# Weight maxima and integers of a quantised FFN, made under the second attention: a whole weight at a time, or single blocks, two per tile

## The chip, the cores and the metric

One core of one Trainium2 chip. Engines: TensorE (PE in the profile; its weight loads are PEld), VectorE (DVE), ScalarE (ACT), GpSimd (POOL) and SyncE (SP), which issues DMAs. Each engine runs its own program in order; they meet through semaphores only. The metric is the time of one execution in microseconds (us); lower is better.

## The reference

Two blocks over `x` (4 x 1024 x 256, so 32 tiles of 128 rows), each a cross-attention to a 77-row context and an FFN, with a layer norm ahead of each. The change is in the preparation of the last FFN, whose weights are quantised row by row:

```python
def _weight_fake_quant(w):
    scale = jnp.max(jnp.abs(w), axis=1, keepdims=True) / QMAX
    return jnp.clip(_ste_round(w / scale), -QMAX - 1.0, QMAX) * scale
xq = _act_fake_quant(x, clip_x[0])
gate = jnp.einsum('bsh,ih->bsi', xq, _weight_fake_quant(w_gate))      # w_gate, w_up: 704 x 256
up = jnp.einsum('bsh,ih->bsi', xq, _weight_fake_quant(w_up))
h = _act_fake_quant(jax.nn.silu(gate) * up, clip_down[0])
return jnp.einsum('bsi,hi->bsh', h, _weight_fake_quant(w_down))       # w_down: 256 x 704
```

## The kernel before, in words

The kernel is written engine by engine, with the order of each engine's program set by hand. It goes through the first attention and first FFN (`steps1`), the second attention (`steps3`, 32 tiles and a few steps to drain), and the second FFN. The change is in `steps3`. One call of `step3(s)` on each engine writes that engine's part of step s:

- PE (`step3` under `block.tensor`): three mask matmuls and 18 score matmuls of tile s (in three groups q = 0, 1, 2 of 5, 5 and 6 heads, one PSUM bank each), then 30 matmuls of probabilities by values of tile s - 2: 20 with the high half of the probabilities (f16), 10 with the low half. They need the transposed tiles `xT3` (scores), `aT` high and `aT` low.
- DVE: adds the attention output of tile s - 3 to x (`tile(j)`, line 1430), takes the maxima of the three score groups (`largest`, line 1379; q = 0 first), makes the low half of the normalised x of tile s + 1 (`low_of_x`, line 1358), two layer-norm statistics and their moments (lines 1206, 1211), two small scalings (lines 1451, 1456), subtracts the maxima (`shift(1)`, `shift(2)`, line 1389), sums the exponentials (line 1397), takes the maximum of the normalised tile (line 1469) and at the end the reciprocals of the sums (line 1405).
- ACT: scales the reciprocals of tile s - 1 (line 984), scales the first maxima (line 953), takes the exponentials of group 0 head by head (line 959), rounds the probabilities of tile s - 1 to f16 (`high`, line 979), takes the exponentials of groups 1 and 2 (`exps`, line 968), and makes three normalised tiles (lines 1000, 1005, 1011).
- POOL: multiplies the probabilities of tile s - 1 by the reciprocals (line 723), the power for the layer norms (line 750 and two small ones), and the low half of the probabilities (`low`, line 732).
- SP: transposes by DMA, in this order: normalised x of tile s + 1 (line 590), `aT` high (line 599) and `aT` low (line 604) of tile s - 1.

Under this, the three FFN weights, already in SBUF as f32 (`gq`, `uq`, `dq`), go through a chain that the second FFN needs: on DVE the largest absolute value of each row, `scale = max / 127` and `winv = 1 / scale` (`row_scales(k)`, k = 0 gate, 1 up, 2 down); on ACT the product with `winv`, written as int8 (`integer_weights(k)`); on POOL a DMA that widens int8 to bf16 (`wq8` to `wb`, line 765); on SP a DMA transpose of the whole weight (line 630). The gate and up weights have NI = 6 blocks of 256 values in a partition, the down weight NC = 2 blocks of 704. `row_scales` stands at the start of steps 3, 5 and 7, `integer_weights` at the end of steps 4, 6 and 8, the widening DMA at the end of steps 5, 7 and 9, the transpose at the end of steps 6, 8 and 10. There is one `winv` for all three weights, so `row_scales(k)` waits with its reciprocal until ACT has used the factors of weight k - 1:

```python
wait(dve, n0["w_integers"], k)
v.reciprocal(winv[:, 0:chunks], scale[:, :]).then_inc(ws, 1)
```

At the start of step 9, DVE spreads the down weight's scales (`spread_scales`, line 1353).

Of the kernel before, what the change touches and what calls it, by code (L numbers as in the profile page):

```python
# [5 lines left out]
P = 128  # L6
# [6 lines left out]
ALU = mybir.AluOpType  # L13
ACT = mybir.ActivationFunctionType
AX = mybir.AxisListType
# [17 lines left out]
def two_block_kernel(nc, x, ctx_in, keep_mask, add_mask, Wq0, bq0, Wk0, bk0, Wv0, bv0, Wo0, bo0,  # L33
# [4 lines left out]
    NC = D // P  # L38
# [9 lines left out]
    I = w_gate.shape[0]  # L48
    NI = -(-I // P)
    IR = I - (NI - 1) * P  # L50
# [28 lines left out]
    with ExitStack() as ctx:  # L79
# [56 lines left out]
        def col(name, n=1):  # L136
            cols[name] = small[:, at[0]:at[0] + n]
            at[0] += n
            return cols[name]
# [27 lines left out]
        sux = col("sux", NI)  # L167
        hmx = col("hmx", NI * NG)
        hmr = col("hmr")
        winv = col("winv", NI)  # L170
        table = col("table")
        hma = col("hma")
        shs = col("shs")
# [90 lines left out]
        gq = arena[:, o:o + NI * D].rearrange("p (m n) -> p m n", m=NI)  # L264
        o += NI * D
        uq = arena[:, o:o + NI * D].rearrange("p (m n) -> p m n", m=NI)
        o += NI * D
        dq = arena[:, o:o + NC * I].rearrange("p (m n) -> p m n", m=NC)
# [8 lines left out]
        wq8 = []  # L277
# [74 lines left out]
        def wait(eng, s, v):  # L352

            if not isinstance(v, int) or v > 0:
                eng.wait_ge(s, v)
# [53 lines left out]
        for k, bank in enumerate((2, 5, 6, 1)):  # L409
            q = 2 * k  # L410
# [21 lines left out]
        ADDMASK_STEPS = 9  # L432
        MASK_ROWS = len(HG) * MR
        full = NI - 1

        FIRST1, LAST1 = -2, NT + 2

# [23 lines left out]
        def vw_landed(j):  # L461

            return n1[f"vw_landed_{j % RING}"], 32 * (j // RING + 1)

        def all_vw_landed(eng):
            for j in range(NJ - RING, NJ):
                eng.wait_ge(*vw_landed(j))
# [9 lines left out]
        def is_tile(t):  # L477
            return 0 <= t < NT

        def landed(name, t):  # L480

            return n3[f"{name}_{t % 2}"], 16 * (t // 2 + 1)
# [45 lines left out]
        def _(sp):  # L528
# [20 lines left out]
            s = n0["w_ffn0_loaded"]  # L549
# [5 lines left out]
            s = n0["small_loaded"]  # L555
# [24 lines left out]
            s = n0["w_ffn1_loaded"]  # L580
# [12 lines left out]
            def step3(s):  # L593
                n, i = n3, s - 1

                def transpose_high():
                    sp.wait_ge(n["P16_high"], 2 * i + 2)
                    wait(sp, n["attn3_out"], i - 1)
                    sp.dma_start_transpose(aT[i % 2][:, 0:NJ, :], P16[i % 2][:, 0, :]).then_inc(landed("aT_high", i)[0], 16)

                def transpose_low():
                    sp.wait_ge(n["P16_ready"], 2 * i + 2)
                    wait(sp, n["attn3_out"], i - 1)
                    sp.dma_start_transpose(aT[i % 2][:, NJ:2 * NJ, :], P16[i % 2][:, 1, :])\  # L604
                        .then_inc(landed("aT_low", i)[0], 16)

                def transpose_last(l, part):
                    j0, j1 = LAST_CHUNKS[part]
                    if l:
                        sp.wait_ge(n["last_lows"], part + 1)  # L610
                    else:
                        sp.wait_ge(n["P16_high"], 2 * i + part + 1)
                    wait(sp, n["attn3_out"], i - 1)
                    sp.dma_start_transpose(aT[i % 2][:, l * NJ + j0:l * NJ + j1, :], P16[i % 2][:, l, j0 * P:j1 * P])\  # L614
                        .then_inc(last_landed(("high", "low")[l], part)[0], 16)

                if is_tile(s + 1) and s != 0:
                    transpose_x(s)
                if is_tile(i) and i < NT - 1:
                    transpose_high()  # L620
                    transpose_low()
                if i == NT - 1:
                    for part in range(2):
                        transpose_last(0, part)
                    for part in range(2):
                        transpose_last(1, part)
                k = (s - 6) // 2
                if s % 2 == 0 and 0 <= k < 3:
                    sp.wait_ge(n0[f"w_widened_{k}"], 16)
                    sp.dma_start_transpose((wgT, wuT, wdT)[k].rearrange("p a n -> p (a n)")  # L630
                                           .rearrange("p (a n) -> p a n", n=P), wb[k])\
                        .then_inc(n0[f"w_transposed_{k}"], 16)
# [30 lines left out]
        def _(pool):  # L663
# [53 lines left out]
            def step3(s):  # L717
                n, i, j = n3, s - 1, s - 3
# [40 lines left out]
                if is_tile(i) and i < NT - 1:  # L759
                    low(0)  # L760
                    low(1)
                k = (s - 5) // 2
                if s % 2 == 1 and 0 <= k < 3:
                    pool.wait_ge(n0["w_integers"], k + 1)
                    nc.gpsimd.dma_start(wb[k], wq8[k]).then_inc(n0[f"w_widened_{k}"], 16)

# [43 lines left out]
        def _(act):  # L810
# [115 lines left out]
                    for i, c in enumerate((clipx, clipd)):  # L926
                        nc.scalar.activation(scr[:, i:i + 1], c, ACT.Exp, scale=-1.0).then_inc(n0["sigmoid_exps"], 1)

            def integer_weights(k):

                act.wait_ge(n0["w_scale_steps"], 3 * k + 3)
                if k < 2:
                    q = wq8[k].rearrange("p (c m n) -> p c m n", c=NC, m=NI)
                    for m in range(NI):
                        last = nc.scalar.activation(q[:, :, m, :], (gq, uq)[k][:, m, :].rearrange("p (c n) -> p c n", c=NC),
                                                    ACT.Copy, scale=winv[:, m:m + 1])
                else:
                    act.wait_ge(n0["w_rows_zeroed"], 3)
                    q = wq8[k].rearrange("p (m c n) -> p m c n", m=NI, c=NC)
                    for c in range(NC):  # L940
                        nc.scalar.activation(q[:, 0:full, c, :], dq[:, c, 0:full * P].rearrange("p (m n) -> p m n", m=full),
                                             ACT.Copy, scale=winv[:, c:c + 1])
                        last = nc.scalar.activation(q[:, full, c, 0:IR], dq[:, c, full * P:I], ACT.Copy,
                                                    scale=winv[:, c:c + 1])
                last.then_inc(n0["w_integers"], 1)

            def step3(s):
                n, i, j = n3, s - 1, s - 3
# [32 lines left out]
                if is_tile(i) and i < NT - 1:  # L981
                    act.wait_ge(n["rec3_ready"], i + 1)
                    wait(act, n["probs3_ready"], 2 * i)
                    nc.scalar.activation(rec3s, rec3, ACT.Copy, scale=PROB_SCALE).then_inc(n["rec3_scaled"], 1)  # L984
                if is_tile(s):
                    exps_by_head()
                if i == NT - 1:
# [18 lines left out]
                if is_tile(j):  # L1006
                    act.wait_ge(n["ln4_shift"], j + 1)
                    if j == LATE:
# [1 line left out]
                            act.wait_ge(n0[f"w_transposed_{k}"], 16)  # L1010
                    nc.scalar.activation(xn4[:, j, :], tile(j), ACT.Identity, scale=rs34[:, 1:2], bias=nm4)\
                        .then_inc(n["xn4_ready"], 1)
                if s == 4:
                    all_vw_landed(act)
                if s in (4, 6, 8):
                    integer_weights((s - 4) // 2)

            steps1(step, {NT: lambda: step3(-2), NT + 1: lambda: step3(-1)})

# [51 lines left out]
        def _(dve):  # L1071
            v = nc.vector
# [262 lines left out]
            wz = n0["w_rows_zeroed"]  # L1335
            weights = ((gq, NI, sg), (uq, NI, su), (dq, NC, sd))

            def row_scales(k):
                raw_w, chunks, scale = weights[k]
                ws = n0["w_scale_steps"]  # L1340
                v.tensor_reduce(scale[:, :], raw_w, AX.X, ALU.max, apply_absolute_value=True).then_inc(ws, 1)
                dve.wait_ge(ws, 3 * k + 1)
                v.tensor_scalar(scale[:, :], scale[:, :], TINY, 1.0 / QMAX, ALU.max, ALU.mult).then_inc(ws, 1)
                dve.wait_ge(ws, 3 * k + 2)

                wait(dve, n0["w_integers"], k)
                v.reciprocal(winv[:, 0:chunks], scale[:, :]).then_inc(ws, 1)

            def spread_scales():

                dve.wait_ge(n0["w_integers"], 2)
                for c in range(NC):
                    v.tensor_copy(sdB[:, c, :], sd[:, c:c + 1].to_broadcast([P, P])).then_inc(n0["sd_spread"], 1)
# [6 lines left out]
            def step3(s):  # L1360
                n, j = n3, s - 3
# [4 lines left out]
                if s == 5:  # L1366
                    all_vw_landed(dve)
                    v.memset(wq8[2].rearrange("p (m c n) -> p m c n", m=NI, c=NC)[:, full, :, IR:P], 0.0).then_inc(wz, 1)
                if s in (3, 5, 7):
                    row_scales((s - 3) // 2)  # L1370
                if s == 9:
                    spread_scales()

                def largest(q):
                    h0, nh = HG[q]
# [77 lines left out]
                if is_tile(j):  # L1453
                    dve.wait_ge(n["ln4_moments"], j + 1)
                    wait(dve, n["rstd34_ready"], s + 2)
                    v.tensor_scalar(ve34[:, 1:2], mv4[:, 1:2], EPS, None, ALU.add).then_inc(n["ln4_var_eps"], 1)  # L1456
                if s == NT:
                    last_part(0, True)
                    last_part(1, True)
# [7 lines left out]
                if is_tile(s - 4):  # L1467
                    dve.wait_ge(n["xn4_ready"], s - 3)
                    v.tensor_reduce(amax[:, s - 4:s - 3], xn4[:, s - 4, :], AX.X, ALU.max,
                                    apply_absolute_value=True).then_inc(n["absmax_ready"], 1)  # L1470
# [21 lines left out]

            dve.wait_ge(n1["x_after_ffn0"], NT)
            steps3(step3)


            n = n4
# [458 lines left out]
```

## Time and profile before

| what | value |
|---|---|
| median of three runs | 551.45 us (551.06 to 552.51) |
| profiled execution, its own time | 552.02 us |
| span of the profiled execution | 550.2 us |
| PE busy | 494.8 us (90%) |
| DVE busy | 466.5 us (85%) |
| ACT busy | 379.9 us (69%) |
| POOL busy | 346.1 us (63%) |

The shares are means over the whole program. In the second attention (from some 209 to 452 us of the span) a tile takes as long as the slowest of several rings, so the views that matter here are those of single tiles: how long each one lasts on PE, and what PE, DVE and ACT wait for in it. In the timeline, "[0.98 <-ACT xn L935]" behind a row says that the engine was idle for 0.98 us just before, and that ACT's line 935 ended it; a tile name stands without its buffer number.

### The profile page before, as it was taken

The page shows a single profiled execution, that of the slowest core. Times are in us where ns is not written, and L with a number is a line of the kernel's source. Part 1 is how long each engine was busy: PE and PEld are TensorE (multiplying, and loading weights), DVE is VectorE, ACT ScalarE, POOL GpSimd, SP SyncE. Part 2 cuts the span into 40 slices and gives each one's busy share as a digit, 9 for nine tenths or more (in the row PEclk, how much of TensorE's full clock was granted, in tenths as well). Part 3 has the DMA queues.
Part 4 walks back from the last instruction along what each step waited for, and adds up shares of the span by engine and source line. Part 5 has one row for each costly group of instructions (what it writes and reads, how often), then busy time and mean ns, then how long its engine had stood idle before and what let it go on. Part 6 is the DMA issues. An engine that isn't in the chain of part 4 may idle for free. (4 is left out here: it accounts for less than half of the span.)

```text
span 550.2 us, 11176 instructions
## 1 busy us (share of the span) xinstructions
PE 494.8 (90%) x3192; PEld 343.9 (62%) x3192; DVE 466.5 (85%) x1364; ACT 379.9 (69%) x1058; POOL 346.1 (63%) x459
## 2 busy tenths in 40 slices
PE   6988999999999987998898999999999856998395
PEld 5776777778777763565565666666666543333283
DVE  2888888999999977889897989989989746999775
ACT  2353545555655656798897888888888715999490
POOL 1123544565555543879788988998989832999230
PEclk9999999999999998899999999999999996999789
DMA  7950012022042065555878675665666642341398
GB/s 254 353 182 2 14 27 40 1 40 40 2 77 39 8 191 106 106 113 116 156 159 137 114 116 106 116 118 113 117 114 116 93 87 56 79 97 39 127 328 281
DMA packets 153263, 60.25 MB, mean 110 GB/s; under 512 B 136021, under 2 KB 148979, under 8 KB 153203
## 3 DMA queue, kind: packets, MB, share of 16 engines
q1 hardware_dynamic: 149295, 50.46, 43.0%
q0 software_dynamic: 3600, 8.91, 4.7%
q8 instruction: 26, 0.43, 0.3%
q10 hardware_dynamic: 308, 0.18, 0.2%
q14 instruction: 34, 0.28, 0.2%
HBM read 13.00 MB, written 4.19 MB: 31 GB/s over the span
## 5 line engine op out<-in xcount | busy, mean ns | idle before, releaser
L1623 PE MATMUL bank<-arena,work 128*128 128x256 f16 (+2 forms) x1536 | 216.5, 299 | 17.7 <-DMA work<-work 16.2
L1623 PEld LDWEIGHTS bank<-arena,work 128*128 128x128 f16 x1536 | 147.3, 98 | 84.5 <-issue 14.5
L1623 PE MATMUL bank<-work 128*128 128x128 f32 (+3 forms) x704 | 124.2, 324 | 2.0 <-POOL work L691 2.0
L1623 PEld LDWEIGHTS bank<-work 128*128 128x128 f32 (+1 forms) x704 | 99.0, 191 | 10.1 <-POOL work L691 3.4
L723 POOL TENSOR_TENSOR work<-work,small 128x770 f32<-128x770 f32 (+1 forms) x63 | 76.2, 1230 | 17.8 <-ACT small L984 17.4
L732 POOL TENSOR_TENSOR work<-work 128x770 f16<-128x770 f32 (+1 forms) x62 | 82.8, 1357 | 6.3 <-ACT work L979 6.1
L959 ACT ACTIVATE work<-bank,small 128x77 f32<-128x77 f32 x160 | 64.1, 413 | 1.1
L1379 DVE TENSOR_REDUCE small<-bank 128x5 f32<-128x385 f32 (+1 forms) x96 | 55.3, 577 | 9.5 <-PE bank L1623 9.3
L1206 DVE BATCH_NORM_STATS2 small<-x_sb 128x6 f32<-128x256 f32 x128 | 51.1, 417 | 1.2 <-DMA x_sb<-in_x 0.5
L979 ACT ACTIVATE work<-work 128x770 f16<-128x770 f32 (+1 forms) x64 | 46.0, 719 | 2.2 <-DVE work L1419 1.4
L1389 DVE TENSOR_TENSOR work<-bank,small 128x385 f32<-128x385 f32 x64 | 38.3, 598 | 6.4
L715 POOL TENSOR_TENSOR x_sb<-x_sb,sdrow 128x256 f32<-128x256 f32 x32 | 23.3, 728 | 31.6 <-DVE sdrow L1266 31.6
L968 ACT ACTIVATE work<-work,small 128x385 f32<-128x385 f32 x64 | 41.5, 649 | 0.5 <-DVE work L1389 0.4
L1397 DVE TENSOR_REDUCE small<-work 128x5 f32<-128x385 f32 x64 | 37.7, 590 | 4.8 <-ACT work L968 2.8
L699 POOL TENSOR_TENSOR small<-small 128x2 f32<-128x2 f32 (+1 forms) x34 | 23.1, 681 | 29.4 <-DVE small L1310 26.5
L1246 DVE SCALAR_TENSOR_TENSOR work<-work,small 128x128 f32<-128x128 f32 x128 | 36.6, 347 | 2.0 <-POOL work L685 1.4
L750 POOL TENSOR_TENSOR small<-small 128x2 f32<-128x2 f32 (+1 forms) x37 | 24.8, 671 | 17.6 <-DVE small L1456 12.8
L1539 DVE TENSOR_REDUCE small<-arena 128x1 f32<-128x512 f32 x48 | 30.1, 676 | 2.3 <-POOL arena L791 2.3
L959 ACT ACTIVATION_READ_ACCUMULATOR work<-bank,small 128x1 f32 x160 | 32.0, 200 | 0.0
L1623 PE MATMUL bank<-work,wuT 128*128 128x512 bf16 x96 | 29.5, 390 | 2.6 <-DVE arena L1534 2.6
L1623 PE MATMUL bank<-wdT,work 128*128 128x256 bf16 x192 | 24.9, 293 | 7.6 <-DMA work<-work 5.5
L1623 PE MATMUL bank<-work,wgT 128*128 128x512 bf16 x96 | 29.8, 393 | 1.2 <-DMA work<-work 0.7
(182 smaller groups left out, 886.8 us busy)
## 6 DMA issues: line engine op xcount, KB each, us to landing
work<-work POOLq DMA_DIRECT2D x15, 384.0 KB, 4.0
out_x<-x_sb SPq DMA_DIRECT2D x7, 512.0 KB, 4.2
x_sb<-in_x SPq DMA_DIRECT2D x3, 1024.0 KB, 12.7
work<-work POOLq DMA_DIRECT2D x7, 256.0 KB, 2.3
work<-work SPq DMA_TRANSPOSE x105, 3.5
xn<-xn POOLq DMA_DIRECT2D x3, 384.0 KB, 3.1
arena<-in_L_xattn_Wk SPq DMA_DIRECT2D x1, 1024.0 KB, 10.7
arena<-in_L_xattn_Wq SPq DMA_DIRECT2D x1, 1024.0 KB, 13.2
```

The lines of the kernel that those rows point to most:

```text
L723: nc.gpsimd.tensor_tensor(part, part, rec3s[:, h0:h0 + nh].unsqueeze(2).to_broadcast([P, nh, L]), ALU.mult).then_inc(n["probs3_ready"], 1)
L732: nc.gpsimd.tensor_tensor(P16[i % 2][:, 1, cols_], es[i % 2][:, cols_], P16[i % 2][:, 0, cols_], ALU.subtract).then_inc(n["P16_ready"], 1)
L959: last = nc.scalar.activation(es[s % 2][:, h * L:(h + 1) * L], banks[3 * (s % 2)][:, h * L:(h + 1) * L], ACT.Exp, scale=unscale[:, 0:1], b ...
L968: nc.scalar.activation(part, part, ACT.Exp, scale=unscale[:, 0:1]).then_inc(n["exp3_done"], 1)
L979: nc.scalar.activation(P16[i % 2][:, 0, cols_], es[i % 2][:, cols_], ACT.Copy).then_inc(n["P16_high"], 1)
L1206: v.bn_stats(st, tile(i)).then_inc(n[tag + "_stats"], 1)
L1246: last = v.scalar_tensor_tensor(dst[:, c, :], dx[:, c, :], mu[:, c:c + 1], xT2[:, c, 0:P], ALU.mult, ALU.add)
L1379: v.tensor_reduce(mx3[:, h0:h0 + nh] if q else nmx, banks[3 * (s % 2) + q][:, 0:nh * L] .rearrange("p (h k) -> p h k", h=nh), AX.X, ALU.ma ...
L1389: v.tensor_tensor(es[s % 2][:, h0 * L:(h0 + nh) * L].rearrange("p (h k) -> p h k", h=nh), banks[3 * (s % 2) + q][:, 0:nh * L].rearrange("p ...
L1397: v.tensor_reduce(sum3[:, h0:h0 + nh], es[s % 2][:, h0 * L:(h0 + nh) * L] .rearrange("p (h k) -> p h k", h=nh), AX.X, ALU.add).then_inc(n[ ...
L1539: v.tensor_reduce(hmxv[:, g, m:m + 1], hT[:, m, bass.ds(g * GW, GW)], AX.X, ALU.max, apply_absolute_value=True).then_inc(n["hmax_ready"], 1)
L1623: return nc.tensor.matmul(o_, l, r, start=start, stop=stop)
```

## The change

`row_scales(k)` falls apart into `row_max(k, m)`, the largest absolute values of one block, and `row_factors(k)`, the two small instructions; `integer_weights(k)` into `integer_rows(k, m)` (one block of gate or up) and `integer_down(c)` (one block of down). Each weight has its own `winv`. DVE takes one block's maximum at the start and one in the middle of steps 3 to 8, and the down weight's two in the middle of steps 9 and 10. ACT makes one block's integers near the start and one at the end of steps 6 to 11, and the down weight's at the end of steps 12 and 13. The widening DMAs go to the ends of steps 9, 12 and 14, the transposes of the weights to the ends of steps 10, 13 and 15, the spreading of the scales to step 14.

```diff
-        winv = col("winv", NI)
+        winv = [col(f"winv{k}", chunks) for k, chunks in enumerate((NI, NI, NC))]
...
+        SCALED = (NI + 2, 2 * NI + 4, 2 * NI + NC + 6)
...
-                k = (s - 6) // 2
-                if s % 2 == 0 and 0 <= k < 3:
+                if s in (10, 13, 15):
+                    k = (10, 13, 15).index(s)
                     sp.wait_ge(n0[f"w_widened_{k}"], 16)
...
-                k = (s - 5) // 2
-                if s % 2 == 1 and 0 <= k < 3:
+                if s in (9, 12, 14):
+                    k = (9, 12, 14).index(s)
                     pool.wait_ge(n0["w_integers"], k + 1)
...
+            def integer_rows(k, m):
+
+                act.wait_ge(n0["w_scale_steps"], SCALED[k])
+                q = wq8[k].rearrange("p (c m n) -> p c m n", c=NC, m=NI)
+                last = nc.scalar.activation(q[:, :, m, :], (gq, uq)[k][:, m, :].rearrange("p (c n) -> p c n", c=NC),
+                                            ACT.Copy, scale=winv[k][:, m:m + 1])
+                if m == NI - 1:
+                    last.then_inc(n0["w_integers"], 1)
...
                     nc.scalar.activation(rec3s, rec3, ACT.Copy, scale=PROB_SCALE).then_inc(n["rec3_scaled"], 1)
+                if s == 6:
+                    all_vw_landed(act)
+                if 6 <= s < 6 + NI:
+                    integer_rows((s - 6) // 3, 2 * ((s - 6) % 3))
                 if is_tile(s):
                     exps_by_head()
...
-                if s == 4:
-                    all_vw_landed(act)
-                if s in (4, 6, 8):
-                    integer_weights((s - 4) // 2)
+                if 6 <= s < 6 + NI:
+                    integer_rows((s - 6) // 3, 2 * ((s - 6) % 3) + 1)
+                if s in (12, 13):
+                    integer_down(s - 12)
...
+            def row_max(k, m):
                 raw_w, chunks, scale = weights[k]
-                ws = n0["w_scale_steps"]
-                v.tensor_reduce(scale[:, :], raw_w, AX.X, ALU.max, apply_absolute_value=True).then_inc(ws, 1)
-                dve.wait_ge(ws, 3 * k + 1)
+                v.tensor_reduce(scale[:, m:m + 1], raw_w[:, m, :], AX.X, ALU.max, apply_absolute_value=True).then_inc(ws, 1)
+
+            def row_factors(k):
+                raw_w, chunks, scale = weights[k]
+                dve.wait_ge(ws, SCALED[k] - 2)
                 v.tensor_scalar(scale[:, :], scale[:, :], TINY, 1.0 / QMAX, ALU.max, ALU.mult).then_inc(ws, 1)
-                dve.wait_ge(ws, 3 * k + 2)
-
-                wait(dve, n0["w_integers"], k)
-                v.reciprocal(winv[:, 0:chunks], scale[:, :]).then_inc(ws, 1)
+                dve.wait_ge(ws, SCALED[k] - 1)
+                v.reciprocal(winv[k], scale[:, :]).then_inc(ws, 1)
...
-                if s in (3, 5, 7):
-                    row_scales((s - 3) // 2)
-                if s == 9:
+                if s == 14:
                     spread_scales()
+                if 3 <= s < 3 + NI:
+                    row_max((s - 3) // 3, 2 * ((s - 3) % 3))
...
                     v.tensor_scalar(ve34[:, 1:2], mv4[:, 1:2], EPS, None, ALU.add).then_inc(n["ln4_var_eps"], 1)
+                if 3 <= s < 3 + NI:
+                    row_max((s - 3) // 3, 2 * ((s - 3) % 3) + 1)
+                if s in (5, 8):
+                    row_factors((s - 5) // 3)
+                if s in (9, 10):
+                    row_max(2, s - 9)
+                if s == 10:
+                    row_factors(2)
```

First place, DVE at the turn from step 4 to step 5 before: behind the reciprocals of step 4 stand the small memset of step 5 and the whole `row_scales(1)` (maxima of the up weight `su`), then the first two instructions of step 5.

```order
L1405 RECIPROCAL small<-small 128x16
L1368 MEMSET xn 128x2x16
L1341 TENSOR_REDUCE su<-arena 128x6
L1343 TENSOR_SCALAR su<-su 128x6
L1347 RECIPROCAL small<-su 128x6
L1430 SCALAR_TENSOR_TENSOR x_sb<-bank,small,x_sb 128x256
L1379 TENSOR_REDUCE small<-bank 128x5
```

DVE at the same turn in the changed program (its line numbers are 6 to 17 higher), up to the middle of step 5: two blocks of the gate weight (`sg`) and, behind the second, the two factors.

```order
L1377 MEMSET xn 128x2x16
L1349 TENSOR_REDUCE sg<-arena 128x1
L1439 SCALAR_TENSOR_TENSOR x_sb<-bank,small,x_sb 128x256
L1388 TENSOR_REDUCE small<-bank 128x5
L1367 TENSOR_TENSOR work<-bank,work 128x256
L1213 BN_STATS small<-x_sb 128x6 x2
L1218 BN_AGGR small<-small 128x2 x2
L1460 TENSOR_SCALAR small<-small 128x1
L1465 TENSOR_SCALAR small<-small 128x1
L1349 TENSOR_REDUCE sg<-arena 128x1
L1354 TENSOR_SCALAR sg<-sg 128x6
L1356 RECIPROCAL small<-sg 128x6
```

One reduction of 1536 values ahead of the step's first maxima has become one of 256 there and one of 256 between the layer norm's scalings and the second maxima; no wait for ACT is left.

Second place, ACT at the turn from step 4 to step 5 before: six blocks of integers stand between the last normalised tile of step 4 and the scaling of the reciprocals of step 5.

```order
L1011 ACTIVATE xn<-x_sb,small 128x256
L935 ACTIVATE xn<-arena,small 128x2x128 x6
L984 ACTIVATE small<-small 128x16
L953 ACTIVATE small<-small 128x5
L959 ACTIVATE work,small<-bank,small 128x77 x5
```

ACT at the turn from step 6 to step 7 in the changed program; the turns to steps 8 to 11 read the same.

```order
L1018 ACTIVATE xn<-x_sb,small 128x256
L934 ACTIVATE xn<-arena,small 128x2x128
L987 ACTIVATE small<-small 128x16
L934 ACTIVATE xn<-arena,small 128x2x128
L956 ACTIVATE small<-small 128x5
L962 ACTIVATE work,small<-bank,small 128x77 x5
```

One block has come to stand on each side of the scaling of the reciprocals, both ahead of the step's exponentials.

## Rows read from the trace of the kernel before

**Rows 1.** Windows between tiles' mask matmuls: length, busy PE, PEld, DVE, ACT, POOL, clock.

```profile
229.55:236.37 6.82, 6.82 (x52) 4.71 (x51) 6.48 (x17) 4.12 (x15) 4.51 (x7) 1.00 0.55 103
...
283.21:292.52 9.31, 7.17 (x52) 4.56 (x53) 7.56 (x21) 7.93 (x24) 9.18 (x10) 1.00 0.87 162
292.52:299.35 6.83, 6.83 (x53) 4.71 (x53) 5.48 (x15) 5.01 (x18) 5.13 (x7) 1.00 0.81 129
...
313.01:327.83 14.82, 13.99 (x104) 9.27 (x104) 13.27 (x36) 13.11 (x41) 13.43 (x16) 1.00 0.71 112
```

**Rows 2.** Timeline, turn to step 5: start, us, engine, line, operation.

```profile
244.46 1.75 DVE L1341 TENSOR_REDUCE su<-arena 128x6 f32<-128x1536 f32 x1
244.80 2.49 ACT L935 ACTIVATE xn<-arena,small 128x256 int8<-128x256 f32 x6
...
247.39 0.19 DVE L1347 RECIPROCAL small<-su 128x6 f32<-128x6 f32 x1 [0.98 <-ACT xn L935]
...
248.00 3.45 PE L1623 MATMUL bank<-arena,work 128*128 128x256 f16 x30 [0.78 <-DVE x_sb L1430]
```

**Rows 3.** Timeline, step 7 and the turn to step 8.

```profile
264.17 0.55 DVE L1379 TENSOR_REDUCE small<-bank 128x5 f32<-128x385 f32 x1
...
268.00 0.64 DVE L1389 TENSOR_TENSOR work<-bank,small 128x462 f32<-128x462 f32 x1
...
268.79 0.68 ACT L968 ACTIVATE work<-work,small 128x462 f32<-128x462 f32 x1
268.92 1.34 SPq L599 DMA_TRANSPOSE work<-work  x1
...
270.17 0.25 DVE L1405 RECIPROCAL small<-small 128x16 f32<-128x16 f32 x1
...
270.64 0.55 DVE L1379 TENSOR_REDUCE small<-bank 128x5 f32<-128x385 f32 x1
270.69 1.50 SPq L604 DMA_TRANSPOSE work<-work  x1
270.73 0.20 ACT L984 ACTIVATE small<-small 128x16 f32<-128x16 f32 x1
...
271.23 0.30 ACT L953 ACTIVATE small<-small 128x5 f32<-128x5 f32 x1 [0.29 <-DVE small L1379]
```

**Rows 4.** Timeline, a first maximum that waits for its scores.

```profile
294.02 0.56 DVE L1379 TENSOR_REDUCE small<-bank 128x5 f32<-128x385 f32 x1 [0.92 <-PE bank L1623]
```

**Rows 5.** Low transposes (line 604), tiles 3 to 16.

```profile
DMA to landing us min/median/max: 3.4/3.5/5.6
```

**Rows 6.** Timeline, widening DMAs and the low halves on PE, steps 8 and 10.

```profile
275.19 1.27 PE L1623 MATMUL bank<-arena,work 128*128 128x256 f16 x10 [0.34 <-DMA work<-work]
...
285.62 0.62 POOL L765 DMA_DIRECT2D xn<-xn  x1
285.70 1.38 SPq L604 DMA_TRANSPOSE work<-work  x1
...
291.32 1.27 PE L1623 MATMUL bank<-arena,work 128*128 128x256 f16 x10 [2.12 <-DMA work<-work]
```

**Rows 7.** Timeline, single instructions of the sizes concerned.

```profile
269.02 0.41 DVE L1469 TENSOR_REDUCE small<-xn 128x1 f32<-128x256 f32 x1
...
276.81 0.98 DVE L1353 COPY arena<-sd 128x128 f32<-128x128 f32 x2
277.20 0.82 ACT L941 ACTIVATE xn<-arena,small 128x640 int8<-128x640 f32 x1
```

**Rows 8.** Timeline, transposes of the weights, and scores that wait for x.

```profile
262.81 1.60 SPq L630 DMA_TRANSPOSE wgT<-xn  x1
...
268.99 3.31 PE L1623 MATMUL bank<-arena,work 128*128 128x385 f16 x18 [0.92 <-DMA work<-work]
...
278.99 1.57 SPq L630 DMA_TRANSPOSE wuT<-xn  x1
...
283.52 2.86 PEld L1623 LDWEIGHTS bank<-arena,work 128*128 128x128 f16 x18 [0.22 <-DMA work<-work]
```

## Prediction: what the change will do to the time

> **What bounds the kernel now.** I read the windows from one tile's mask matmuls to the next first. Call M(s) the time at which PE starts the mask matmuls of tile s. The reader is to see that an undisturbed tile lasts 6.82 to 6.83 with PE busy all through, at the full clock, and that tiles 3 to 11, under which the weights are prepared, go from M(3) = 229.55 to M(12) = 299.35: 69.80 for nine tiles, where nine times 6.83 is 61.47. So at most 8.3 us are to be had [rows 1]. The timeline then shows two different causes.
>
> The first is what the change is about. Call L(s) the start of DVE's first maximum of tile s. At the turn to step 5 DVE's whole-weight reduction of 1.75 stands ahead of L(5); ACT's six blocks run for 2.49 beside it, and DVE waits 0.98 more for ACT because of the shared factors; PE then waits 0.78 for x [rows 2]. Step 7 shows the same with the down weight.
>
> The second is the DMA. At step 9 the widening DMA is issued at 285.62, the low transpose of the probabilities 0.08 later; PE waits 2.12 for that transpose, in a tile (10) that has no weight work on DVE or ACT and lasts 9.31 [rows 1, 6]. Normally such a transpose lands 3.5 after its issue [rows 5]; here it takes 291.32 - 285.70 = 5.6, and the one beside the widening of step 7 takes 275.19 - 270.69 = 4.5 [rows 3, 6].
>
> **Rings.** Step 7 shows how thin the cover is [rows 3]. From L(7) = 264.17 to L(8) = 270.64, DVE and ACT need 6.47, only 0.36 less than PE's 6.83. In L(s)'s time: the second shift ends at 4.47, the last exponentials start at 4.62 (a slack of 0.11, after some 0.04 of signalling), the high transpose is issued at 4.75, the reciprocals start at 6.00, the low transpose at 6.52. This gives, with 3.5 to land, 3.4 for thirty matmuls [rows 2] and 1.2 for the ten low ones (291.32 to 292.52) [rows 1, 6]: M(s+1) at least M(s) + 6.83; M(s+2) at least L(s) + 11.6 by the high half, and L(s) + 12.8 by the low half beside a widening (5.1 to land, the middle of 4.5 and 5.6); L(s) at least M(s) + 1.5 (292.52 to 294.02) [rows 1, 4].
>
> **What the change removes.** The reductions, their wait for ACT and the lumps at three turns. **What it adds.** A block of maxima has no row. Below it is 1.75 / 6 = 0.29 [rows 2], above it the 0.41 of a reduction of the same 256 values [rows 7]; I take 0.35, the middle, as successive instructions overlap a little. A block of integers is 2.49 / 6 = 0.41 [rows 2]; I take 0.40 for the same reason. A down block of maxima is 704 / 256 of the price, 0.75 to 0.8; a down block of integers is 0.82 and a small piece [rows 7], estimated at 1.0. The two factors cost 0.4 (0.19 for a reciprocal [rows 2], about as much for the scaling, two short waits). Totals hardly change: twelve small and two long blocks are 5.8 on DVE, where three reductions of about 1.75 stood, and ACT's work is the same 7. So spreading cannot free engine time; it can use the 0.36 of slack of eleven tiles, drop the serial wait, and meet the widening DMAs in another phase.
>
> By the Trainium skill's page VectorE: DVE Perf Modes, section on the TRN2 errata, every instruction reading SBUF pays a fixed 58 cycles, so many small tiles pay per tile and blocks of 512 or more are better; that speaks against the change. By it a block costs 314 / 0.96 = 327 ns (an estimate), six cost 0.3 us more than one reduction, and the sum below would come out 0.3 us lower than with 0.35.
>
> **Where each lies.** The first block of DVE, between the reciprocals and L(s+1), is on the ring: 0.35. The second pushes the shift: 0.35 less the slack of 0.11, so 0.24. The factors go through whole. ACT's block at a step's end moves the scaling of the reciprocals, which stands 0.56 behind DVE's [rows 3], to 0.97; the next block ends some 0.5 later, so the first exponentials start at 1.48 behind the reciprocals instead of 1.06 (270.17 to 271.23): 0.42, of which DVE's first block covers all but 0.07 where both stand. A down block of integers pushes them by 0.64.
>
> From L(3) = 231.05 (229.55 + 1.5), with 6.47 + 0.59 = 7.06 a tile and 0.4 more in tiles 5 and 8 (and 0.09 for a memset): L(4) to L(8) are 238.11, 245.26, 252.72, 259.78, 266.84; then 273.95 and 281.06 (0.64 each) and 288.57 (1.04). PE: M(4) to M(6) 236.38, 243.21, 250.04 without a wait; M(7) = L(5) + 11.6 + 0.34 (the factors also delay the high half) = 257.2, then M(8) 264.4, M(9) 271.4, M(10) 278.8, always from the high half: waits of 0.2 to 0.6 a tile. The widening of step 9 gives M(11) = 273.95 + 12.8 + 0.42 = 287.2, a wait of 1.6 on PE; but DVE is late itself, so L(11) = 288.7, only 0.1 above its own ring. M(12) = 294.0.
>
> **The queue of SP.** Each weight's transpose is moved past four or five tiles, but stands where it stood, between a low transpose and the next x. The x of tile 10 landed 4.5 after the start of the transpose of the second weight, that of tile 8 6.2 after that of the first, where PE waited 0.92 [rows 8]. I take 5.3. The low transpose of step 10 would start at 288.7, the weight's at 290.0, x land at 295.3, while PE wants it at 294.3: 1.0 lost. So L(12) = 296.4, M(13) = 301.9, L(13) = 303.4. The widening of step 12 gives M(14) = 296.4 + 12.8 = 309.2 (0.5 lost), M(15) = 316.1; the transpose of step 13 costs tile 15 about 1.1; the spreading, now in step 14, adds its 0.98 [rows 7] and makes L(14) = 311.4; the widening of step 14 gives M(16) = 324.3.
>
> No added wait holds a queue: POOL waits at the ends of steps 9, 12 and 14 for integers made a step earlier, and behind it stands only the next scaling of probabilities; each widening still costs POOL 0.62 [rows 6], counted above at 0.4 in the next low transpose. The weights are needed from tile 21 on; the last transpose starts at about 326, in tile 16.
>
> **Sum.** Before, M(16) = 327.83, but tiles 14 and 15 took 14.82 instead of 13.66 without any weight work [rows 1]. If that 1.16 comes again on top, the gain is 327.83 - 324.3 - 1.16 = 2.4; if it hides under the widening of the same step, 3.5. I take 2.8, nearer to the first, since the cause isn't in the weights. The profiled execution took 552.02, so 549.2; the median of the three runs is 0.57 below it, so 548.7.
>
> **Rivals.**
> One: the collisions keep their full price, as tile 10 did with 2.5 over 6.83 [rows 1]. If DVE and ACT do not lag when the three widenings come, these cost 7.5 instead of the 3.5 in my sum (1.6, 0.5 and 1.4), while the waits of tiles 6 to 9, some 1.5, go; the gain falls by 2.5 to 0.3: 551.2, no change. For it speaks that PE was caught up at tile 10; against it, that ACT and DVE carry more than 6.83 a tile here.
>
> Two: slower, by SP's queue. If the x behind each weight transpose lands after 6.2 as in [rows 8], with the low transpose ahead of it delayed by the widening, tiles 12, 15 and 17 lose 2.0 to 2.5 each, together 6.6 instead of my 2.1, and the gain of 2.8 becomes a loss of 1.7: 553.2. It decides once x lands more than 6 behind; the 4.5 of the second weight speaks against it.
>
> Three: more gain. If the small blocks cost 0.29 and overlap with waits, the ring stays under 6.83 in tiles 3 to 8 and DVE arrives at each widening with slack: about 2 more, 546.7.
>
> Four: the fixed cost per instruction. If a block holds its engine for 0.5 with its signal, tiles 3 to 11 gain 0.3 each: 2.5 lost, 551.2, no change. The page named above is about this term, and by its own figure it would be the smaller price. The ACT rows of 0.41 speak against it.
>
> **How the numbers follow.** About 0.3% (1.65 us) is what a measurement of this kernel can tell from no change. My forecast (gain 1.7 to 3.6) has 0.50, rival one 0.17, two 0.10, three 0.13, four 0.10. Faster: 0.50 and 0.13, less a little for the lower edge of the forecast, 0.61; slower 0.11; same 0.28. The range leaves out rival two and the far end of three: 546.7 to 551.4; the forecast's own is 547.9 to 549.8.
>
> **What would show it.** Right: no wait of DVE for ACT's integers, PE's waits of tiles 5 to 8 gone or split into some tenths, L(s) steps of about 7.06 in tiles 3 to 8, tile 10 and tiles 13 and 15 long beside the widenings, M(16) at about 324 to 325. Wrong: L(s) steps above 7.3; x landing late behind a weight transpose by more than 1.5; or waits of more than 2 at each widening.

## The result, and the profile after

| kernel | median | runs | profiled execution (span) | M(3) | M(16) | stretch |
|---|---|---|---|---|---|---|
| before, as forecast from | 551.45 us | 3 | 552.02 (550.2) | 229.55 | 327.83 | 98.28 |
| before, beside the change | 552.12 us | 20 | | | | |
| changed | 549.83 us | 20 | 550.34 (548.6) | 231.04 | 326.90 | 95.86 |

The ratio is 0.9956, 95% interval 0.9937 to 0.9975: 0.44% faster, some 2.4 us, where 0.5% (2.8 us) was forecast. The stretch is M(16) - M(3), the mask matmuls of tile 3 to those of tile 16, all that the change touches but the transpose of the last weight. It is 2.42 shorter. The profiled executions differ by only 1.7, since the part ahead of tile 3 happened to take 1.5 longer after; so the stretch is the better measure of a single profile, and the ratio that of the time.

The windows of the changed kernel, with the columns of [rows 1] (tiles 3, 4, 6, 7, 10, 11, 12, and 14 with 15):

```profile
231.04:237.86 6.82, 6.82 (x53) 4.71 (x53) 5.59 (x16) 4.72 (x16) 5.22 (x7) 1.00 0.60 103
237.86:244.68 6.82, 6.82 (x52) 4.71 (x53) 6.29 (x18) 6.00 (x20) 6.00 (x8) 1.00 0.60 115
251.50:258.80 7.30, 7.05 (x52) 4.64 (x52) 6.73 (x20) 6.64 (x21) 6.03 (x8) 1.00 0.57 110
258.80:266.18 7.38, 6.99 (x53) 4.65 (x53) 7.08 (x20) 7.12 (x22) 6.05 (x8) 1.00 0.56 109
280.88:290.28 9.40, 7.16 (x52) 4.56 (x52) 9.04 (x24) 8.52 (x25) 9.03 (x10) 1.00 0.78 134
290.28:297.11 6.83, 6.83 (x52) 4.72 (x52) 5.56 (x16) 6.29 (x21) 5.09 (x6) 1.00 0.95 164
297.11:303.94 6.83, 6.83 (x52) 4.70 (x52) 6.20 (x17) 6.50 (x21) 6.00 (x8) 1.00 0.62 118
311.20:326.90 15.70, 13.89 (x103) 9.33 (x102) 14.10 (x38) 13.39 (x41) 14.55 (x17) 1.00 0.91 162
```

The reader is to see that tiles 3, 4 (and 5) are undisturbed, tiles 6 and 7 lose half a us each, tile 10 loses 2.57, where it lost 2.48 before (9.31 in [rows 1]), tiles 11 and 12 nothing, and tiles 14 and 15 together 2.0, all of it in tile 15 (8.87). Of the tiles not shown, 8, 9 and 13 lose 0.2, 0.8 and 0.4.

The turn to step 5, that of [rows 2], in the timeline of the changed kernel:

```profile
245.80 0.25 DVE L1414 RECIPROCAL small<-small 128x16 f32<-128x16 f32 x1
...
246.02 0.42 DVE L1349 TENSOR_REDUCE sg<-arena 128x1 f32<-128x256 f32 x1
...
246.36 0.20 ACT L987 ACTIVATE small<-small 128x16 f32<-128x16 f32 x1
...
246.75 0.55 DVE L1388 TENSOR_REDUCE small<-bank 128x5 f32<-128x385 f32 x1
```

From the reciprocals to L(5) it is 0.95, where the whole weight and its wait for ACT had taken 3.6 (L(5) was 9.61 behind L(4)). The first maxima of tiles 4, 5 and 6 stand at 239.60, 246.75 and 254.19: steps of 7.15 and 7.44. Beside the widenings, the waits that answer to [rows 6], and the transpose of the first weight:

```profile
282.93 0.77 POOL L766 DMA_DIRECT2D xn<-xn  x1
283.02 1.32 SPq L605 DMA_TRANSPOSE work<-work  x1
...
289.08 1.26 PE L1640 MATMUL bank<-arena,work 128*128 128x256 f16 x10 [2.14 <-DMA work<-work]
...
291.78 1.90 SPq L631 DMA_TRANSPOSE wgT<-xn  x1
293.76 1.34 SPq L591 DMA_TRANSPOSE work<-work  x1
...
297.43 2.92 PE L1640 MATMUL bank<-arena,work 128*128 128x385 f16 x16
...
325.71 1.27 PE L1640 MATMUL bank<-arena,work 128*128 128x256 f16 x10 [1.58 <-DMA work<-work]
```

The low transpose of step 9 lands 6.06 after its issue. The x behind the weight transpose lands 2.6 after its own issue, 4.6 after the start of the weight's transpose, and makes nobody wait: the scores at 297.43 follow their mask at once.

### The profile page after: what moved, and what is told of

The parts are those of the page before. It is cut to its first block, busy times and chain, and to the rows that moved or that the text cites. A ratio compares the mean times of both kernels' runs of the same rounds, so it can differ in the third digit from the quotient of the medians.

```text
span 548.6 us, 11186 instructions
## 1 busy us (share of the span) xinstructions
PE 495.5 (90%) x3192; PEld 344.6 (63%) x3192; DVE 467.6 (85%) x1375; ACT 381.3 (70%) x1058; POOL 346.4 (63%) x459
## 4 chain that ended last, share of the span: by engine, by line
PE 20%; ACT 8%; DMA 7%; DVE 7%; issue 4%; POOL 4%; SPq 0%; DVEq 0%; POOLq 0%; ACTq 0%
PE bank L1640 19%; DMA work<-work 7%; ACT work L1074 2%; DVE small L1556 2%; POOL work L733 1%; ACT work L962 1%; POOL work L724 1%; DVE arena L1551 1%; ACT work L1052 1%; ACT work L971 1%; ACT work L982 1%; DVE work L1599 1%; DVE small L1388 0%; ACT xn L1045 0%; POOL small L751 0%
```

## The experiments

Each was timed against the kernel before on its own chip; the stretch is from its one profile.

| run | what | ratio to before | 95% interval | M(3) to M(16) | stretch |
|---|---|---|---|---|---|
| 1 | own factors alone | 0.9962 | 0.9940 to 0.9983 | 228.32 to 325.18 | 96.86 |
| 2 | DMAs moved alone | 1.0020 | 0.9997 to 1.0043 | 230.47 to 329.88 | 99.41 |
| 3 | changed, ACT whole | 1.0008 | 0.9982 to 1.0033 | 230.41 to 330.10 | 99.69 |
| 4 | changed, DVE whole | 1.0003 | 0.9986 to 1.0019 | 229.14 to 328.29 | 99.15 |
| 5 | changed, no widening | 0.9915 | 0.9890 to 0.9940 | 230.72 to 325.63 | 94.91 |
| 6 | changed, widening in halves | 1.0041 | 1.0018 to 1.0064 | 228.86 to 325.32 | 96.46 |
| 7 | own factors, halves | 1.0031 | 1.0008 to 1.0055 | 229.01 to 328.39 | 99.38 |
| 8 | DVE whole, factors mid-step | 0.9951 | 0.9930 to 0.9972 | 230.08 to 326.11 | 96.03 |
| 9 | changed, again | 0.9945 | 0.9921 to 0.9970 | 229.15 to 325.01 | 95.86 |
| 10 | own factors, again | 0.9973 | 0.9943 to 1.0002 | 231.20 to 329.25 | 98.05 |
| 11 | run 8, scales spread later | 0.9961 | 0.9935 to 0.9986 | 228.78 to 324.21 | 95.43 |
| 12 | changed, widening earlier | 0.9954 | 0.9932 to 0.9975 | 230.34 to 325.82 | 95.48 |

**1. The shared factors alone.**

```diff
-        winv = col("winv", NI)
+        winv = [col(f"winv{k}", chunks) for k, chunks in enumerate((NI, NI, NC))]
...
-                wait(dve, n0["w_integers"], k)
-                v.reciprocal(winv[:, 0:chunks], scale[:, :]).then_inc(ws, 1)
+                v.reciprocal(winv[k], scale[:, :]).then_inc(ws, 1)
```

(ACT's lines read `winv[k]` in place of `winv`.)

> The kernel before, with factors of their own for each weight and nothing else. The measure beside the time is the stretch from the mask matmuls of tile 3 to those of tile 16: 98.3 us before, 95.9 after, 88.8 undisturbed. If ACT's block of 2.49 us at the turn is what holds the step and DVE's wait stands beside it (my theory), DVE's two waits of 1.0 and 1.2 go, but the exponentials still start after ACT's integers: 0.3 to 0.6 per turn, the stretch 97.3 to 97.9, the time 0.1 to 0.2% lower. Rival, the serial wait was the whole loss: the stretch about 96, the time as after (0.4% lower).

It gave 0.9962, nearly what the whole change gives, so my theory had the wait too small. The timeline of this kernel at the turn to step 5:

```profile
243.69 1.75 DVE L1341 TENSOR_REDUCE su<-arena 128x6 f32<-128x1536 f32 x1
244.03 2.49 ACT L935 ACTIVATE xn<-arena,small 128x256 int8<-128x256 f32 x6
...
245.68 0.19 DVE L1346 RECIPROCAL small<-su 128x6 f32<-128x6 f32 x1
...
246.14 0.55 DVE L1378 TENSOR_REDUCE small<-bank 128x5 f32<-128x385 f32 x1
...
246.43 0.20 ACT L984 ACTIVATE small<-small 128x16 f32<-128x16 f32 x1
...
246.73 0.30 ACT L953 ACTIVATE small<-small 128x5 f32<-128x5 f32 x1
```

Here the two pieces lie side by side and end together: L(5) is ready while ACT ends its integers, and the first exponentials' scaling follows at once. Before, L(5) came only after ACT's integers, and all of DVE's work to L(5) then stood on the path. The steps from L(4) to L(5) and L(6) to L(7) take 8.67 and 8.64 instead of 9.61 and 9.85: 0.9 and 1.2 gained, not 0.3 to 0.6. Run 10, the same kernel, repeats them: 8.67 and 8.63.

**2. The DMAs alone.** In the kernel before, only the two conditions `s in (9, 12, 14)` and `s in (10, 13, 15)` of the diff.

> The kernel before with only the widening DMAs and the transposes of the weights moved to the places of the changed kernel. My theory: the pieces on DVE and ACT cost PE some 3 us in tiles 5 to 8 as before, the widenings now meet a PE that has caught up and cost up to 2 each: stretch 97 to 98.5, time within 0.2% of before. Rival, the gain came from moving the DMAs away from the weight work: stretch 96 or less, 0.4% lower.

1.0020, stretch 99.4, a little longer than expected by either theory. Moving the DMAs away from the weight work gains nothing.

**3 and 4. One half of the splitting undone.**

```diff
-                if 6 <= s < 6 + NI:
-                    integer_rows((s - 6) // 3, 2 * ((s - 6) % 3) + 1)
-                if s in (12, 13):
-                    integer_down(s - 12)
+                if s in (6, 9):
+                    for m in range(NI):
+                        integer_rows((s - 6) // 3, m)
+                if s == 12:
+                    for c in range(NC):
+                        integer_down(c)
```

(and `integer_rows` at the start of the steps goes.)

> The changed kernel with ACT's integers in whole weights again, at the ends of steps 6, 9 and 12 (DVE in single blocks, DMAs as in the changed kernel). My theory: 2.4 us on the ring of DVE and ACT at once cost PE more than 0.4 a tile: two turns with 0.5 to 1 each lost and tile 11 to 13 also: stretch 96.5 to 97.5, 0.1 to 0.3% above the changed kernel. Rival, where ACT's blocks stand does not matter since the total is the same: 95.9.

```diff
+                if s in (5, 8, 10):
+                    whole((5, 8, 10).index(s))
-                if 3 <= s < 3 + NI:
-                    row_max((s - 3) // 3, 2 * ((s - 3) % 3))
```

(`whole` is one reduction and `row_factors`; the single blocks go.)

> The changed kernel with DVE's maxima in whole weights again, at the starts of steps 5, 8 and 10 (ACT in single blocks, DMAs as in the changed kernel). My theory: a whole weight with its factors is 2.1 us on the ring, six blocks with theirs 2.2, so the stretch stays within 0.5 of 95.9. Rival, the split of the maxima is where the gain is: stretch 97 or more.

Each lost the whole gain; the first expectation missed by 2 us of stretch, the second by 3. The timeline of run 4 tells why:

```profile
266.91 2.40 POOL L724 TENSOR_TENSOR work<-work,small 128x770 f32<-128x770 f32 x2 [0.58 <-ACT small L987]
267.57 0.84 DVE L1359 TENSOR_SCALAR su<-su 128x6 f32<-128x6 f32 x1
...
283.18 2.40 POOL L724 TENSOR_TENSOR work<-work,small 128x770 f32<-128x770 f32 x2
283.54 2.07 DVE L1359 TENSOR_SCALAR sd<-sd 128x2 f32<-128x2 f32 x1
```

The scaling of two numbers in each partition takes 2.07 where six took 0.17 in the kernel before. It begins while POOL multiplies the probabilities, and ends at 285.61, just behind POOL's product (285.58); the other ends at 268.41, POOL's first product (1.48 long) at 268.39. On the ring this makes the steps to L(8) and L(10) 9.28 and 10.72. In run 3, the spreading of the scales was caught alike: two copies took 2.44 instead of 0.98 [rows 7], a step of 10.09; the first whole weight of integers, at the end of step 6, makes the step from L(7) to L(8) 8.46, against 7.05 in the changed kernel. So run 3 does not price the split of ACT's work by itself.

**8. The factors moved away from POOL's product.** Run 4 with `row_factors` in the middle of the step:

```diff
                     v.tensor_scalar(ve34[:, 1:2], mv4[:, 1:2], EPS, None, ALU.add).then_inc(n["ln4_var_eps"], 1)
+                if s in (5, 8, 10):
+                    row_factors((5, 8, 10).index(s))
```

> The changed kernel with DVE's maxima in whole weights at the starts of steps 5, 8 and 10, as tried above, but the two factors in the middle of the step as in the changed kernel. Above, the scaling of 2 to 6 factors took 0.84 and 2.07 us instead of 0.17, each time until POOL's product by the reciprocals ended. If that wait on POOL is the cause (theory), it goes here, since POOL is done by the middle of those steps: the steps from L(8) to L(9) and L(10) to L(11) shorten by 0.7 and 1.9, stretch 96.2 to 97.2 instead of 99.2, time near the changed kernel. Rival, the whole reductions on the ring are the cost: stretch stays above 98.5, time as before.

It came out as the theory said, a little better: 0.9951, stretch 96.03. The down weight's turn in its timeline:

```profile
281.53 1.56 DVE L1353 TENSOR_REDUCE sd<-arena 128x2 f32<-128x1408 f32 x1
281.96 0.77 POOL L766 DMA_DIRECT2D xn<-xn  x1
282.76 2.40 POOL L724 TENSOR_TENSOR work<-work,small 128x770 f32<-128x770 f32 x2
285.36 0.16 DVE L1358 TENSOR_SCALAR sd<-sd 128x2 f32<-128x2 f32 x1
```

The scaling comes after POOL's product and takes 0.16. The steps to L(8) and L(10) are 8.32 and 8.41. So whole maxima are as good as single blocks here, once nothing of DVE waits for ACT or POOL at the turn.

**5. No widening.** POOL's three DMAs are left out; SP waits for the integers instead.

> The changed kernel without the three widening DMAs (the bf16 copies of the weights are left out, so the transposes of the weights move what lies there). My theory: tiles 10, 13 and 15 lose their 2.6, 0.4 and 2.0 us over 6.83, some of the lag of DVE and ACT shows instead: stretch from tile 3 to tile 16 91.3 to 92.5 instead of 95.9, 0.6 to 0.8% below the changed kernel, about 1.1% below before. Rival, those waits are random late landings: stretch 95 or more.

0.9915 beside 0.9956 and 0.9945 (on other chips): 0.3 to 0.4%, about half of what I expected, and a stretch only 0.95 shorter. Tile 10 falls from 9.40 to 8.44 and tile 13 from 7.26 to 6.83, but tile 15 only from 8.87 to 8.78. In this kernel, with no widening at all, PE still waits at two of the three tiles:

```profile
287.82 1.27 PE L1636 MATMUL bank<-arena,work 128*128 128x256 f16 x10 [1.20 <-DMA work<-work]
...
324.44 1.27 PE L1636 MATMUL bank<-arena,work 128*128 128x256 f16 x10 [1.04 <-DMA work<-work]
```

The DMA view of this kernel for the window 282 to 288, in which the first of these low transposes was in flight:

```profile
q1 hardware_dynamic: 3154, 0.78, 95.9%
q8 instruction: 1, 0.02, 1.2%
```

One packet of the instruction queue (16 KB) moved in it, as in the changed kernel's window (282 to 288) and in that of the late landing of the kernel before (319 to 325, no widening near). The landing at tile 10 of the kernel before [rows 6] has one too: its transpose was in flight from 285.70 to 291.3, and this is the view of that kernel for 288 to 292:

```profile
q8 instruction: 1, 0.02, 1.5%
```

I counted the low transposes from 229 to 436 us in all fourteen traces. The 310 with no packet of that queue and none of a widening in their flight landed after 3.4 to 4.6, median 3.5. The median of the 22 with a widening alone is 4.5, of the 54 with the instruction packet alone 5.0 (3.3 to 5.6), of the 20 with both 5.8. In runs 1 and 10 the low transpose of step 14 landed after 3.4, before the packet or just as it came, and tile 15 lost nothing (6.83). So the long landings go with both, and tile 10 has both, before and after. That the fetch of instructions makes a transpose late is what these rows suggest; no run moved the fetch by itself, so it isn't shown.

**6 and 7. The widening in halves.**

```diff
-                if s in (9, 12, 14):
-                    k = (9, 12, 14).index(s)
+                if s in (9, 10, 12, 13, 14, 15):
+                    k, e = ((0, 0), (0, 1), (1, 0), (1, 1), (2, 0), (2, 1))[(9, 10, 12, 13, 14, 15).index(s)]
...
-                    nc.gpsimd.dma_start(wb[k], wq8[k]).then_inc(n0[f"w_widened_{k}"], 16)
+                    nc.gpsimd.dma_start(wb[k][:, e * words:(e + 1) * words], wq8[k][:, e * words:(e + 1) * words])\
+                        .then_inc(n0[f"w_widened_{k}"], 16)
```

(The transposes follow a step later; run 7 does the same to run 1, at steps 5 to 10.)

> The changed kernel with each widening in two DMAs of half the size, at the ends of steps 9 and 10, 12 and 13, 14 and 15, the transposes of the weights at the ends of steps 11, 14 and 16. If the delay of the low transpose goes by the bytes in front of it (my theory), a half costs 1 us and hides in its slack of about 1 where DVE and ACT have no lag: stretch 93 to 94.5, 0.2 to 0.4% below the changed kernel. Rival, each widening DMA costs its full delay whatever its size: six waits, stretch 97 or more.

> The kernel before with own factors per weight and the widening in halves, at the ends of steps 5 to 10, the transposes of the weights at the ends of steps 7, 9 and 11. The stretch of own factors alone was 96.9, 6.2 us of it in two tiles beside a widening. If halves hide, 94 to 95, 0.7% below before, and the single blocks are not needed for it; rival as for the split above: 97.5 or more.

1.0041 and 1.0031: both are slower than their unsplit kernels, by 0.6 to 1.0%. My theory failed, but the rival's six waits did not come either. The longest wait that is new in run 7 is for x, as its matmuls are scores:

```profile
300.86 1.61 SPq L630 DMA_TRANSPOSE wdT<-xn  x1
302.56 1.58 SPq L590 DMA_TRANSPOSE work<-work  x1
...
307.42 6.59 PE L1624 MATMUL bank<-arena,work 128*128 128x385 f16 x48 [1.94 <-DMA work<-work]
```

That x stood behind the weight's transpose, which the edit had moved a step later, and landed 4.8 after its issue. In run 6 the waits of 1.6 at tile 13 and 1.1 at tile 16 are also for x behind such a transpose; at tiles 10 and 15 it still waits 1.6 and 1.3 for low halves. Tile 16 of run 6, beyond the stretch, lasts 9.63, as PE's clock was granted at its lower level, 1.2 GHz, from 326.9 to 330.3. So the loss is shown, but it belongs to halves and later transposes together; what halves alone cost is open.

**9 and 10. The change and the factors alone, on one chip.**

> The changed kernel itself, on one chip with the next run, to part two theories of the gain. Theory A (the forecast's): the single blocks use the slack of many tiles and give most of it. Theory B, after the own factors alone gave 0.9962: the gain is the wait of DVE for ACT's integers, and the single blocks give nothing on top. Ratio to before 0.9956 again, by both.

> Own factors alone, beside the run above. A: 0.998 to 0.999, clearly above the changed kernel. B: within 0.001 of the changed kernel.

0.9945 and 0.9973: neither theory as it was put. The factors alone give 0.3 to 0.4% in both runs, the whole change 0.4 to 0.6%; in the profiles the stretch goes from 98.3 to 96.9 and 98.1 with the factors, to 95.9 twice with the change. Four intervals overlap, so the share of the single blocks (0.1 to 0.3%) is likely, and not shown by the times; the interval of run 10 even reaches 1.0002. Its stretch is not a fair measure beside run 1's 96.86: behind a wait of PE of 2.27 at tile 10 the granted clock fell to its lower level, 1.2 GHz, and ten low matmuls took 2.31 instead of 1.27:

```profile
292.10:295.40 3.30, 3.18 (x15) 1.70 (x16) 0.50 (x2) 0.97 (x3) 2.97 (x4) 0.50 0.71 135
```

With tile 11 (7.23 instead of 6.83) this made some 1.4 of the 98.05. In the profiles of run 1 and of the changed kernel the clock stayed full behind waits of 2.34 and 2.14.

**11 and 12. Two attempts at more.** In run 11 the copies of the scales go, one each, to the middles of steps 20 and 22; in run 12 the widening stands ahead of POOL's low halves instead of behind them.

> Whole maxima with the factors in the middle of the step (ratio 0.9951), and the spreading of the scales taken from the start of step 14 into the middles of steps 20 and 22, one copy each. The two copies held the step from L(13) to L(14) at 7.8 us. If a copy costs about 0.5 to 0.9 on the ring of DVE and ACT in a tile that has 0.36 of slack and a PE some 0.7 ahead, that goes: the step 6.8 to 6.9, the stretch 0.5 to 1 shorter than 96.0, the time 0.1 to 0.2% lower. Rival, hidden anyway behind the late low transposes of tile 15: the time as 0.9951.

> The changed kernel with each widening issued ahead of POOL's low halves, some 3 us earlier in the same step. If it is the order of the DMAs that decides who is late (theory), the high transpose, issued at 4.75 of the step, is late instead of the low one, with less slack: the same price or more, stretch 95.5 to 98. Rival: the low transpose is the only one at its limit, then the price of the widenings goes: stretch 94 to 95, 0.2 to 0.4% below the changed kernel.

Run 11: the step from L(13) to L(14) falls from 7.83 to 7.24, the stretch to 95.4, the time is not parted from run 8. Run 12: no change in the time, stretch 95.5, and neither theory: PE waits 2.01 at tile 10, still for the low transpose.

```profile
279.60 0.77 POOL L763 DMA_DIRECT2D xn<-xn  x1
280.40 2.67 POOL L733 TENSOR_TENSOR work<-work 128x770 f16<-128x770 f32 x2
...
283.10 1.33 SPq L605 DMA_TRANSPOSE work<-work  x1
...
288.28 1.27 PE L1640 MATMUL bank<-arena,work 128*128 128x256 f16 x10 [2.01 <-DMA work<-work]
```

That transpose lands after 5.1, as in run 5 without any widening, but POOL's issuing of 0.77 ahead of the low halves starts it 2.9 behind M(10), where it was 2.1 in run 5 and in the changed kernel. So no version that does all the work beats the changed kernel clearly; run 8 equals it with 3 reductions for maxima instead of 14.

## Why the prediction was right or wrong

**The ring of DVE and ACT: right.** Steps of 7.06, 7.15 and 7.46 from L(3) to L(6) were forecast; they took 7.07, 7.15 and 7.44. The price of 0.35 for a block was right. So was PE's part: tiles 3 to 5 without a wait, 0.5 lost in each of tiles 6 and 7 (forecast 0.3 and 0.4), 0.2 and 0.8 in 8 and 9 (forecast 0.2 and 0.6). One step was 0.3 longer than said (L(6) to L(7), 7.38, just beyond the 7.3 that was to show the forecast wrong), and the factors of step 8 took 0.25 more because they, too, ended with POOL's product.

**What the change removes: the weight was laid on the wrong part.** The forecast named DVE's wait for ACT but gave it no price of its own, and the expectation of run 1 put it at 0.3 to 0.6 a turn; the spreading over tiles with 0.36 of slack was taken as the main matter. Run 1 shows 0.9 and 1.2 us at two turns for the wait alone, half to nine tenths of the gain by the times (0.38% of 0.44%, and 0.27% of 0.55% on one chip); run 8 shows that the split of DVE's maxima adds nothing.

**The widenings: place right, cause in part wrong.** A loss of 1.6 was forecast at tile 10, it was 2.57 (2.14 of it PE's wait), as the low transpose landed after 6.06 and not 5.1. At tile 13 0.5 was forecast, 0.43 came; at tile 15 1.4, and 2.04 came. Run 5 shows that most of it isn't the widening's: without it tile 10 is 1.0 shorter, tile 13 0.4 and tile 15 0.1, where the sum had laid 1.6, 0.5 and 1.4 on it. The 5.6 of [rows 6] from which the 5.1 was made had an instruction packet in its flight as well as the widening.

**The queue of SP: wrong.** 1.0 at tile 12 and 1.1 at tile 15 were forecast for x behind the weights' transposes; PE lost nothing at tile 12 and 0.23 at tile 15. The term was x's landing, taken as 5.3 after the start of the weight's transpose, the middle of two cases: it was 4.6 and 4.5, as in the shorter case of [rows 8]. At tile 12 the longer wait at tile 10 had also pushed PE back, so that at the start of the weight's transpose (291.78) it had its mask of tile 12 5.3 ahead (297.11), not 4.0. So tile 10 cost 1.0 more and tile 12 1.1 less than forecast. That these two errors cancel, so that the sum (2.4 to 3.5, with 2.8 taken) held against a measured 2.4, is luck.

**The late landing of the kernel before** (1.16 in tiles 14 and 15) likely came again in tile 15, as the nearer of the two cases in the sum had it: without any widening run 5 still waits 1.04 at that place, and the instruction packet is there in both.

**Rivals.** One (full price at all three widenings) came near at tiles 10 and 15, by more than the widening, and not at tile 13; two and four did not happen. Three's small blocks were not what helped.

## What to carry to other kernels

Look first for a piece of preparation that makes one engine wait for another at a turn, here through a shared small buffer: with buffers of their own, the two pieces lie side by side and cost the longer one, not the sum. Splitting a piece pays only while each part fits the slack of its tile; and a part that is moved must be looked at against what the neighbouring engine does at that moment, as run 4 lost 3 us of stretch by scalings of two and six numbers. Before a late DMA is laid to its neighbour, look at what else was in flight: here a kernel without that neighbour kept more than half of the wait.

## What the runs showed of the hardware that had not been expected

DVE's scaling of two or six f32 numbers a partition, 0.16 to 0.17 alone, took 0.84 and 2.07 when it began during POOL's multiplication, and ended 0.02 to 0.03 after it; the copies of run 3 did the same, 0.08 after it. The wait of 2.07 reached over two of POOL's products, back to back and 1.49 and 0.95 long: the end of the first did not let DVE in. The 0.98 for two copies in [rows 7] was not undisturbed either: the first took 0.84, beside POOL's low halves, the second 0.22. It happened in the changed kernel as well:

```profile
269.02 2.40 POOL L724 TENSOR_TENSOR work<-work,small 128x770 f32<-128x770 f32 x2 [0.75 <-ACT small L987]
...
271.03 0.42 DVE L1354 TENSOR_SCALAR su<-su 128x6 f32<-128x6 f32 x1
```

(271.45, against POOL's 271.42.) The layer norm's scalings of one number a partition, in the same stretch, kept their 0.15, and so did the reductions. By the Trainium skill, page SBUF — State Buffer, section Who interferes with whom, DVE's copies and scalings in their two-port mode and POOL share a pair of ports under an exclusive lock, and whichever starts second is blocked until the first is done, while a reduction never contends. The rows agree: the wait ends with POOL's instruction, and run 8, which moves only the factors, gets the 0.5% back. That these scalings ran in that mode is not seen in any row.
